# Expert steps from tile 12 on, three closed pages ahead of the open ones, and edge-weight masks behind the chunk tables in a GNN and MoE kernel

### Which function is being tuned?

```python
def gnn(feat, weight, w_comp, loop_weight, h_bias, norm, src, dst, etypes):
    W = einsum('rb,bio->rio', w_comp, weight)          # 8 relations from 4 bases
    Hr = einsum('ni,rio->nro', feat, W)
    agg = segment_sum(Hr[src, etypes] * norm, dst, num_segments=6250)
    return relu(agg + feat @ loop_weight + h_bias)

def ffn(x, gate_w, gate_b, w1, b1, w2, b2, gamma, beta):
    topk_vals, topk_idx = top_k(x @ gate_w + gate_b, 2)
    topk_w = softmax(topk_vals)
    h = relu(einsum('bsh,ehf->bsef', x, w1) + b1)
    expert_out = einsum('bsef,efh->bseh', h, w2) + b2
    moe = sum(topk_w[..., None] * take(expert_out, topk_idx), axis=2)
    return layernorm(x + moe) * gamma + beta

x = x + gnn(layernorm(x), ...)
x = x + ffn(layernorm(x), ...)
```

### What was edited?

- `MIX_FROM` is 12 and no more 14: the steps begin two tiles earlier, 78 of 113 are mixed in (74 before), and 35 are left for the tail (39 before).
- The open pages take steps 81 to 96 (`OPEN_AT`), behind three closed pages (steps 78 to 80) that wait for an earlier build only. Before they took steps 74 to 89. `SPLIT`, from which ACT and no more DVE moves the result out of PSUM, goes from step 82 to 89. One more build (tile 47) is made.
- In all of the tail (from step 78) b2 is loaded as one row and added by a matmul with a row of ones; before, from step 82 on.
- The eight masks of the edge weights, and PE's and ACT's work on them, stand behind the tables; their loads go behind the second store of normalised rows. The order of `stats` and `norms` changes with it.
- In the last iteration of PE's loop the second step stands ahead of `queue_turn` and `turn2`.

```diff
-MIX_FROM = 14
+MIX_FROM = 12
@@
-OPEN_END = MIXED_STEPS + EXPERTS
-SPLIT = MIXED_STEPS + EXPERTS // 2
+OPEN_AT = MIXED_STEPS + 3
+OPEN_END = OPEN_AT + EXPERTS
+SPLIT = OPEN_AT + EXPERTS // 2
+ROW_FROM = MIXED_STEPS
@@
-BUILDS = [t for t in range(BUILD_FIRST, TILES - 1, 2) if certain(t - 2) < MIXED_STEPS]
+BUILDS = [t for t in range(BUILD_FIRST, TILES - 1, 2) if certain(t - 2) < OPEN_AT]
 def needed_build(s):
     for i, t in enumerate(BUILDS):
-        if s < MIXED_STEPS and certain(t) > s:
+        if s < OPEN_AT and certain(t) > s:
             return i, t
     return len(BUILDS), TILES - 1
@@
-    return 16 * (s // RING + 1) + 16 * len([n for n in range(s % RING, s + 1, RING) if n >= SPLIT])
+    return 16 * (s // RING + 1) + 16 * len([n for n in range(s % RING, s + 1, RING) if n >= ROW_FROM])
@@ sync: loads
-            sp.dma_start(w2_all[:, 0:BLOCKS * P].bitcast(I32), kind_n).then_inc(kinds_loaded, 16)
-            sp.dma_start(weight_a, weight_n[:, 0:in_w1 * PASS * P]).then_inc(kinds_loaded, 16)
-            sp.dma_start(weight_b, weight_n[:, in_w1 * PASS * P:BLOCKS * P]).then_inc(kinds_loaded, 16)
@@
             for g in range(X_GROUPS):
                 store_xn(g)
+                if g == 1:
+                    sp.dma_start(w2_all[:, 0:BLOCKS * P].bitcast(I32), kind_n).then_inc(kinds_loaded, 16)
+                    sp.dma_start(weight_a, weight_n[:, 0:in_w1 * PASS * P]).then_inc(kinds_loaded, 16)
+                    sp.dma_start(weight_b, weight_n[:, in_w1 * PASS * P:BLOCKS * P]).then_inc(kinds_loaded, 16)
@@ sync: tail
-                    if s < SPLIT:
-                        sp.dma_start(w2_s[s % RING], w2_cat[bass.ds(expert_of(s), P), :]
-                                     ).then_inc(w2_loaded[s % RING], 16)
-                    elif s < STEPS:
+                    if s < STEPS:
@@ scalar
             for n in range(X_GROUPS):
-                normalise(n)
                 if n + 1 < X_GROUPS:
                     std(n + 1)
-                if n in (2, 4, 5, 6):
-                    keep_weights((2, 4, 5, 6).index(n))
-            for n in range(2):
-                keep_turned(n)
+                normalise(n)
+                if n == 3:
+                    keep_turned(0)
+            for w in range(len(PASSES)):
+                keep_weights(w)
@@
-                if 2 + t < X_GROUPS:
-                    keep_turned(2 + t)
+                if 1 + t < X_GROUPS:
+                    keep_turned(1 + t)
@@ vector: order ahead of the tiles (relation_mask was between stats and norms)
             stats(0)
             kinds()
             edge_numbers()
+            stats(1)
             norms(0)
-            stats(1)
             chunk_ranges()
+            stats(2)
             norms(1)
-            relation_mask(0)
-            relation_mask(1)
...
             tile_tables()
+            for use in range(USES):
+                relation_mask(use)
@@ vector: queue_row
-                b = MIXED_STEPS if last else min(certain(t), MIXED_STEPS)
+                b = OPEN_AT if last else min(certain(t), OPEN_AT)
@@
-                    v.tensor_copy(moe_t[:, MIXED_STEPS:OPEN_END], in_turn[:, :])
+                    v.tensor_copy(moe_t[:, OPEN_AT:OPEN_END], in_turn[:, :])
@@ vector: add_b2
-                v.tensor_tensor(yo[s % RING][:, :], y_p[:, 0:D], w2_s[s % RING][:, 4 * D:5 * D], ALU.add
-                                ).then_inc(yo_ready, 1)
+                if s >= ROW_FROM:
+                    v.tensor_copy(yo[s % RING][:, :], y_p[:, 0:D]).then_inc(yo_ready, 1)
+                else:
+                    v.tensor_tensor(yo[s % RING][:, :], y_p[:, 0:D], w2_s[s % RING][:, 4 * D:5 * D], ALU.add
+                                    ).then_inc(yo_ready, 1)
@@ tensor: ahead of the tiles (weigh(0) to weigh(7) were between the table transposes)
             mm(bank[6][:, 0:TILES], ones[0:1, :], fst[:, :], start=True, stop=True).then_inc(first_spread, 1)
-            for use in range(3, 7):
-                weigh(use)
+            turn_x(0)
@@
-            turn_x(0)
-            turn_x(1)
+            for use in range(USES):
+                weigh(use)
@@ tensor: down
-                behind = s >= SPLIT
+                behind = s >= ROW_FROM
@@ tensor: loop
-                if 2 + t < X_GROUPS:
-                    turn_x(2 + t)
+                if 1 + t < X_GROUPS:
+                    turn_x(1 + t)
+                if t == TILES + 1:
+                    step(b)
                 if t - 2 in BUILDS or t - 2 == TILES - 1:
                     queue_turn(t - 2, builds)
                     builds += 1
                 if 1 <= t <= TILES:
                     turn2(t - 1)
-                if b is not None and t != TILES:
+                if b is not None and t < TILES:
                     step(b)
```

More of the change, by code:

```diff
@@ L1007, in _ @@
             edge_numbers()
+            stats(1)
             norms(0)
-            stats(1)
             chunk_ranges()
+            stats(2)
             norms(1)
-            relation_mask(0)
-            relation_mask(1)
-            stats(2)
             over_partitions()
+            stats(3)
             norms(2)
-            relation_mask(2)
-            stats(3)
             first_chunks()
+            stats(4)
             norms(3)
-            relation_mask(3)
-            stats(4)
-            relation_mask(4)
+            stats(5)
             norms(4)
-            stats(5)
-            relation_mask(5)
+            stray_chunks()
+            stats(6)
             norms(5)
-            stats(6)
-            relation_mask(6)
+            stray_tiles()
             norms(6)
-            stray_chunks()
-            relation_mask(7)
-            stray_tiles()
             tile_tables()
+            for use in range(USES):
+                relation_mask(use)
             v.tensor_scalar(valid[:, :], part[:, :], LAST - 0.5, None, ALU.is_lt)
@@ L1222, in queue_row @@
                 if last:
-                    v.tensor_copy(moe_t[:, MIXED_STEPS:OPEN_END], in_turn[:, :])
+                    v.tensor_copy(moe_t[:, OPEN_AT:OPEN_END], in_turn[:, :])
                     v.tensor_copy(moe_t[:, OPEN_END:STEPS],
-                                  sums_p[0:1, ROW_AT + MIXED_STEPS:ROW_AT + STEPS - EXPERTS])
+                                  sums_p[0:1, ROW_AT + OPEN_AT:ROW_AT + STEPS - EXPERTS])
                 dve.drain().then_inc(moe_ready, 1)
@@ L1282, in close_pages @@
                 v.tensor_scalar(keep_q[:, :, 1:TILES], rows_q, 0.0, None, ALU.is_equal)
-                v.tensor_scalar(last_q[:, :, 1:TILES], rows_q, EXPERTS + MIXED_STEPS - 0.5, float(EXPERTS), ALU.is_ge,
+                v.tensor_scalar(last_q[:, :, 1:TILES], rows_q, EXPERTS + OPEN_AT - 0.5, float(EXPERTS), ALU.is_ge,
                                 ALU.mult)
@@ L1288, in last_closings @@
             def last_closings():
-                v.scalar_tensor_tensor(ends_q[:, :, 0], order[:, :], float(EXPERTS + MIXED_STEPS), used[:, :],
+                v.scalar_tensor_tensor(ends_q[:, :, 0], order[:, :], float(EXPERTS + OPEN_AT), used[:, :],
                                        ALU.add, ALU.mult)
@@ L1433, in _ @@
             nc.tensor.transpose(bank[6][0:2 * TILES, 0:P], ends[:, :], ident[:, :]).then_inc(ends_turned, 1)
-            weigh(0)
-            weigh(1)
             pe.wait_ge(ends_max, 1)
@@ L1438, in _ @@
                                 ).then_inc(ends_back, 1)
-            weigh(2)
             pe.wait_ge(first_ready, 1)
             mm(bank[6][:, 0:TILES], ones[0:1, :], fst[:, :], start=True, stop=True).then_inc(first_spread, 1)
-            for use in range(3, 7):
-                weigh(use)
+            turn_x(0)
             pe.wait_ge(stray_ready, 1)
             nc.tensor.transpose(bank[7][0:TILES, 0:P], out_w[:, :], ident[:, :]).then_inc(stray_turned, 1)
-            weigh(7)
             pe.wait_ge(stray_max, 1)
```

### Where does the old version spend its time?

How to read it: one execution, slowest core, us unless ns; L and a number is a source line. 1 busy time by engine, 2 the same in 40 slices (tenths; PEclk the granted TensorE clock), 3 DMA queues, 4 the chain that set the end, 5 groups by cost and what they waited for, 6 DMA issues and landing times.

```text
span 1506.1 us, 32595 instructions
## 1 busy us (share of the span) xinstructions
PE 1268.0 (84%) x8263; PEld 1153.3 (77%) x8263; DVE 855.4 (57%) x3952; ACT 299.9 (20%) x877; POOL 1029.8 (68%) x1070
## 2 busy tenths in 40 slices
PE   2477786878799989989898989999988998899992
PEld 2466775767688988888888878888888887888882
DVE  6715565454546565556555555556455555417998
ACT  3411100000011111112121111111111112334330
POOL 2477777777777777777777777777777773017762
PEclk9679888778799999999999999999999999899997
DMA  9554443443577777777777777777776765799997
GB/s 389 199 149 125 119 126 112 132 125 116 165 229 241 237 256 231 244 233 234 243 248 232 245 231 244 249 234 241 231 248 226 236 222 158 264 342 387 388 376 262
DMA packets 167679, 345.14 MB, mean 229 GB/s; under 512 B 41145, under 2 KB 103618, under 8 KB 167106
## 3 DMA queue, kind: packets, MB, share of 16 engines
q0 software_dynamic: 49728, 135.86, 29.3%
q10 hardware_dynamic: 50544, 121.05, 23.8%
q1 hardware_dynamic: 67218, 86.07, 16.6%
HBM read 286.88 MB, written 55.55 MB: 227 GB/s over the span
## 4 chain that ended last, share of the span: by engine, by line
PE 34%; POOL 23%; issue 16%; DVE 12%; DVEq 6%; DMA 6%; POOLq 1%; SPq 1%; ACT 0%; ACTq 0%
POOL rows_all L611 19%; PE bank L1466 8%; PE bank L1554 8%; PE bank L1511 7%; PE bank L1568 7%; DVEq L429 2%; POOL disp_d L631 2%; PE bank L1508 2%; DMA hT_all<-weight_in 1%; POOL rows_r L619 1%; PE bank L1396 1%; DMA disp_d<-yo 1%; DMA rows_all<-xn_d,idx_h 1%; DVEq L1357 1%; DVE xnT_all L1380 1%
## 5 line engine op out<-in xcount | busy, mean ns | idle before, releaser
L611 POOL DMA_INDIRECT rows_all<-xn_d,idx_h x784 | 755.4, 964 | 253.1 <-issue 249.0
L1466 PE MATMUL bank<-hot_all,rows_all 128*128 128x128 f32 x3136 | 400.2, 282 | 31.3 <-DMA rows_all<-xn_d,idx_h 31.1
L1466 PEld LDWEIGHTS bank<-hot_all,rows_all 128*128 128x128 f32 x3136 | 375.4, 195 | 41.7 <-issue 23.4
L1554 PE MATMUL bank<-xdT,w_all 128*128 128x128 f32 x1808 | 238.1, 289 | 0.0
L1554 PEld LDWEIGHTS bank<-xdT,w_all 128*128 128x128 f32 x1808 | 228.9, 205 | 0.1
L1050 DVE SCALAR_TENSOR_TENSOR hot_all<-iota_n,dw_h 128x128 f32<-128x128 f32 x784 | 218.8, 346 | 10.1 <-PE bank L1466 4.7
L1568 PE MATMUL bank<-w_all,hT_all 128*128 128x256 f32 x904 | 218.7, 385 | 0.5 <-issue 0.5
L1511 PE MATMUL bank<-const_s,zts 128*128 128x256 f32 x784 | 191.4, 400 | 0.0
L1568 PEld LDWEIGHTS bank<-w_all,hT_all 128*128 128x128 f32 x904 | 164.9, 193 | 28.8 <-issue 10.9
L1511 PEld LDWEIGHTS bank<-const_s,zts 128*128 128x128 f32 x784 | 160.9, 205 | 25.8
L780 ACT ACTIVATE hT_all<-bank,w_all 128x128 f32<-128x128 f32 x452 | 129.2, 368 | 190.5 <-PE bank L1554 158.4
(11 more groups left out here) (244 smaller groups left out, 1317.4 us busy)
## 6 DMA issues: line engine op xcount, KB each, us to landing
w_all<-w_in ACTq DMA_DIRECT2D x74, 640.0 KB
w_all<-w_in ACTq DMA_DIRECT2D x74, 514.0 KB
w_all<-w_in SPq DMA_DIRECT2D x39, 514.0 KB
w_all<-w_in SPq DMA_DIRECT2D x31, 512.0 KB
rows_all<-xn_d,idx_h POOLq DMA_INDIRECT x784
disp_d<-zeros SPq DMA_DIRECT2D x47, 256.0 KB, 9.9
xd<-disp_d ACTq DMA_DIRECT2D x74, 128.0 KB
disp_d<-yo ACTq DMA_DIRECT2D x71, 128.0 KB
```

Source lines behind the costliest of these rows:

```text
L611: g.indirect_dma_start(out=rows[k], out_offset=None, in_=xn_d, in_offset=bass.IndirectOffsetOnAxis(ap=idx_h[t % IDX_RING][:, k:k + 1], axi ...
L1466: last = mm(windowed(h, at), rows_[:, h * P:(h + 1) * P], hot_.rearrange("p (b n) -> p b n", b=BASES), start=start, stop=stop, skip_group_ ...
L1554: last = mm(h_p[s % 2][:, f * P:(f + 1) * P], w1_s[s % RING][:, k * FF + f * P:k * FF + (f + 1) * P], xdT[s % RING][:, k, :], start=(k == ...
```

### What were the times without the change?

| | |
|---|---|
| time, median of 3 runs | 1504.41 us (1501.69 to 1505.08) |
| the profiled execution's own time | 1507.88 us |
| its span in the trace | 1506.1 us |
| mean granted TensorE clock | 0.926 |
| PE busy | 1268.0 us (84%) |
| POOL busy | 1029.8 us (68%) |
| DVE busy | 855.4 us (57%) |
| ACT busy | 299.9 us (20%) |
| DMA | 345.14 MB, mean 229 GB/s |
| first gather of source rows | starts at 69.19 us |
| a mask of the edge weights on DVE (eight of them) | 1.28 us the longest |
| last scatter starts; first tail step of an open page loads its rows | 1289.75 us; 1297.04 us |
| first gather of expert rows (`gather_y`) | starts at 1346.1 us |

### What was expected?

The prediction took POOL to set the pace from the first gather to the end of the mixed tiles. Its sum was 1504.4 + 45 (loop) + 10 (clock) - 10 (start) + 5 (tail) = 1554 us, range 1505 to 1585.

### Did it help?

Slower: a run takes 4.1% more time than it did.

| | before | after |
|---|---|---|
| time, median | 1503.05 us (1501.46 to 1505.08, 4 runs) | 1564.67 us (1560.11 to 1568.47, 4 runs) |
| ratio, 95% interval | | 1.0408 (1.0376 to 1.0440) |
| the profiled execution's own time | 1507.88 us | 1564.35 us |
| span | 1506.1 us | 1562.5 us |
| PE / POOL / DVE busy | 1268.0 / 1029.8 / 855.4 us | 1267.7 / 1030.7 / 861.5 us |

What follows compares the result with a forecast made beforehand.

Steps and rivals of the forecast that it cites:

- 55 us for the loop with its clock term: In the tiles: 2.5 us lost in each of 18 odd tiles, 45 us, plus some 10 if PE's clock drops.
- steps in tiles 12 and 13 are free in themselves: Tiles 12 and 13: PE has slack below tile 14 (busy 37.91 of 50 us), so earlier steps cost it nothing.
- The loop and its price: Odd tiles: ACT's load waits for scatter t-2; two tiles take 50.7 us instead of 48.2, 45 us in all.
- The clock: In the tiles: some 10 us more if PE's clock drops after the waits, as where PE idled more (0.83 against 0.98).
- The 10 us gained ahead of the first gather: Before the first gather: eight masks and the wait for the weights leave the DVE chain, 10 us gained.
- The 5 us lost in the tail: Tail: open pages stand three steps (11 us) deeper, less 3 us of PE's scatter wait and some traffic: 5 us lost.
- four steps fewer in the tail are worth nothing: Tail: four steps of 3.7 us go, but the end hangs on DVE, 19.5 us for each seven tiles.
- The rival: In the tiles: scatters land under 3 us or PE's lag absorbs the wait; about 1498 us; faster given 0.17.

### Why was the prediction right: a load that waits for the next tile's scatter?

Forecast was 1554 us (1505 to 1585), and slower with a chance of 0.79. Measured were 1564.67 us.

**Main cause.** The change starts the expert steps two tiles earlier. The pages of a step then have to be loaded sooner after the scatter that fills them: in odd tiles ACT's load of step rows asks for the scatter of tile t - 2, which POOL issues only in tile t + 1, where it asked for that of t - 4. ACT stands at the load; the relu behind it comes late, PE's second layer waits for the relu, the products and the summing of gathered rows for PE, and POOL, which sets the pace of this kernel by its 0.95 us calls 0.30 us apart, for the buffers. This wait alone, put into the kernel before with nothing else changed, brought it to 1554.75 us, 3.4% (50.5 us) by the ratio to the kernel before beside it. Taken away from the changed kernel by building the table of closed pages after each tile, so that no load asks for a scatter younger than t - 3, it left 1510.35 us, 0.4% above the kernel before. The gathers' waits for PE tell the same: 4.1 us before, 56.9 with the change, 52.0 with the wait alone, 2.7 with the table after each tile.

The forecast fell 10.7 us short. Its 55 us for the loop with its clock term met some 54; the tail cost 12.5 us and not 5, and the earlier start brought 5 us and not 10. Behind the 55 stand errors that cancelled, so the closeness of that term is in part luck.

- **That steps in tiles 12 and 13 are free in themselves** was right: with the table after each tile the tiles took 1182.9 us, before 1182.6.
- **The loop and its price** were right in the sum, and two terms erred against each other. The forecast took 5.3 us from the scatter's second call to its landing and 10 us from there to the next gather, two tiles in 50.7 us. A loop is the two tiles from one such scatter to the next. In the one that starts at 1021.80 us it was 2.4 us to the landing and 13.4 us from there (1024.20 to 1037.59), and two tiles took 52.5 us (to 1074.32), with one gather for leftover chunks more than usual. The landing of 5 to 6 us came from the last scatter of the kernel (6.35 us); in the changed kernel the median of the landings that the trace shows is 2.4 us. PE was to wait 7 us for the relu and waited 2.38; what was longer is the way behind it, over ACT's load and relu (3.7 us from the landing), the second layer (2.50 us), the products (1.91 and 4.00) and the first sums.
- **The clock**, a term of 10 us of its own beside 45 for the wait, was put too low, and the wait too high. In the loop above the granted clock was 0.50 (1.2 GHz) from 1030 to 1032 us, and the products took 1.91 and 4.00 us for 1.03 and 3.62 in the tile before. The windows of two such loops of the changed kernel, and of the same tiles before (length, busy us of PE, PEld, DVE, ACT, POOL; clock, DMA share, GB/s):

```profile
666.70:716.04 49.34, 43.55 (x309) 40.61 (x309) 27.73 (x136) 9.16 (x28) 36.53 (x39) 1.00 0.68 231
716.04:769.46 53.42, 47.51 (x313) 43.98 (x313) 27.68 (x137) 9.15 (x28) 37.56 (x40) 0.94 0.68 225
```

```profile
656.14:704.22 48.08, 44.54 (x315) 41.57 (x314) 28.17 (x145) 9.72 (x31) 36.49 (x39) 1.00 0.76 239
704.22:753.75 49.53, 44.27 (x315) 41.43 (x315) 28.21 (x142) 9.55 (x31) 37.65 (x40) 1.00 0.77 244
```

  The loop at full clock cost 1.3 us, the one at 0.94 3.9. In the 17 loops from 406 to 1281 us it is so throughout: the three at 1.00 cost 1.3, 1.4 and 2.6 us, the ten at 0.97 0.9 to 3.8, the four at 0.94 3.9 to 4.8. As an estimate from the three at full clock, the wait by itself is some 31 us of the 49.3 and the clock the rest; no run takes them apart. The mean clock hides this: between 420 and 1250 us it is 0.97 in both kernels. It fell in the kernel before as well, but there POOL set the pace and two tiles took 48.0 to 49.7 us.
- **The 10 us gained ahead of the first gather** were half right. The first gather starts 10.4 us earlier, but the kernel before with this part alone took 1496.95 us for 1501.94, 5 us less. What takes the other half is open.
- **The 5 us lost in the tail** were too few: 12.5 us. With steps from tile 14 and the rest of the change kept, the kernel took 1509.07 us, and with the open pages first again 1498.24 (0.83%, 12.5 us, by their ratios to the kernel before). Two things were mis-sized. A step ahead of the first gather of expert rows takes 4.55 us and not 3.7, since the row of b2 costs PE 0.62 us and the second layer 0.19, so three steps are 13.7 us and not 11. And in the changed kernel the closed pages filled no wait: the forecast let them run in the 3 us in which PE waited for the last scatter. The chain of the changed kernel shows another wait in its place:

```profile
1331.54 5.26 DMA disp_d<-yo
...
1337.72 3.50 DMA xd<-disp_d
```

  SP begins the tail only when the results of the steps before are stored. That landing, at 1336.8 us, releases the load of the first tail step, a closed page, and PE sits idle for 2.64 us until its rows are there at 1341.26. From the last scatter (1331.94) to that step it is 9.3 us, nearly the 9.4 us from the last scatter to the first open page before (1289.75 to 1299.16). That this wait is what the closed pages met is read from the chain; it was not taken away in a run. With steps from tile 14 the three pages cost 11.5 us in that stretch, so there some 2 us of a wait were filled.
- **That four steps fewer in the tail are worth nothing** was right. With the table after each tile and 35 steps left the kernel was at 1.0043 of the kernel before, with steps from tile 14 and 39 left at 1.0047. From the first gather of expert rows to the end it is 160 us in the kernels before and after (160.0 and 160.4) and in those of the experiments between 159.4 and 162.3, whether the tail had 35 steps or 39. DVE mixes and emits at 19.5 us for seven tiles, and what counts is when it can begin.
- **The rival**, that scatters land in under 3 us or PE's lag absorbs the wait, and that then only the two ends count (1498 us), fell, though its first condition came true: the scatters landed in 2.4 us in the median. A short landing does not open the loop. ACT's relu still ended 6.1 us after the second call had begun, PE still waited 2.38 us, and from the landing to the next gather it was 13.4 us.

The parts add up in ratios to before: +3.6% (about 54 us) for the steps from tile 12, +0.83% (12.5 us) for the closed pages ahead, nothing within the error for b2 as a row, -0.35% (5 us) for the masks behind the tables; together 4.08%. They add up to the measured value by construction, since each is the difference of two kernels that stand next to each other between before and after; the first is borne out by itself, by the run with the wait alone (3.4%).

The Trainium skill, page "PSUM — Partial Sum Buffer", section "Engine vs sequencer instructions", says that the queues of ScalarE, VectorE and GpSimd are strict FIFO. The trace agrees: the relu behind the load began 1.7 us after the load was let go and not before, with 13.89 us of idle time ahead of it. The Trainium skill, page "DMA: Bandwidth & Descriptors", section "Anatomy of one DMA — SWDGE (gpsimd) path", puts a transfer from GpSimd at about 2.0 us plus its bytes over 436 GB/s, by which an estimate for the 128 KB of a scatter call is 2.3 us. The trace of the changed kernel agrees in the middle of the kernel, with 2.4 us in the median from the start of a scatter call to its landing, 128 KB each. The last scatter of the kernel before took 6.35 us; there the measurement decides.

### What carries over to other kernels?

When a consumer moves closer to its producer in a pipeline over tiles, write down for each odd and even tile which tile's transfer it asks for and in which tile that is issued; a table that is built every second tile makes the youngest request one tile younger than the average. A wait for a transfer that another engine issues in the next iteration ties the two engines into a loop, and its price is the length of that loop less the tiles it spans, here 1 to 5 us on two tiles of 48 to 50 us, however little the waiting engine has to do (ACT was 19% busy). Work that is moved out of a tail brings nothing while the tail's end hangs on when its last stage can begin. And a landing time is to be read from a transfer of the same stage: the last scatter took 6.35 us, those amid the tiles 2.4 us in the median.

### What did the runs show of the hardware?

- Behind a wait of PE of 2 to 3 us the granted clock can fall to 1.2 GHz, and it need not: after 2.38 us of waiting the products of a tile took 5.91 us (1.91 and 4.00) for 4.65 (1.03 and 3.62) in the tile before, with the clock at 0.50 from 1030 to 1032 us; in the kernel with the wait alone it stayed at 1.00 behind a wait of 2.10 us, and the first group took 1.05 us. Where that wait stood on the path that sets the pace, two tiles took 3.9 to 4.8 us more than before at a mean clock of 0.94 and 1.3 to 2.6 at 1.00, while the mean over the tiles with steps was 0.97 before and after.
- Indirect transfers from POOL follow each other every 1.25 us (0.95 us and 0.30 between them), whether the DMA engines move 131 GB/s in all (350 to 400 us) or 239 (800 to 1000 us), the transfers' own 128 KB each included; some 940 of them are 1,180 us of this kernel.
- The same indirect scatter of 128 KB lands 2.4 us after its call begins amid the tiles, and took 6.3 us as the last one, before and after the change. Why was not looked into.
- A second layer that follows the row of b2 is longer, 1.92 us for 1.73, at the same granted clock (1.00). Why was not looked into.
